# Cross-attention and feed-forward on eight cores: a padded rope product, another order of first loads, and a reordered score stage

**Trace summary.** One profiled execution on the slowest core, in us unless ns is written; L12 is line 12 of the kernel. 1 busy time (PEld: TensorE's weight loads), 2 busy tenths in 40 slices (PEclk: granted clock), 3 DMA queues, 4 the chain that ended last, 5 costly groups with the idle time before them and its releaser, 6 DMA issues.

```text
span 155.8 us, 2259 instructions; the slowest of 8 cores (142.3 to 155.8 us)
## 1 busy us (share of the span) xinstructions
PE 141.7 (91%) x816; PEld 131.7 (85%) x816; DVE 81.6 (52%) x197; ACT 59.6 (38%) x115; POOL 17.1 (11%) x28
## 2 busy tenths in 40 slices
PE   7980968999999999999999999999999899999950
PEld 7970969998999889798989999999998798898820
DVE  0006738766453423525167453643378588867771
ACT  3030026157877800201022889444540544334300
POOL 7000400022966000000000000000001200000000
PEclk9999699999999995555599999999999999999996
DMA  3999999254897778999999991000000000000003
GB/s 104 225 139 301 305 332 365 92 126 157 183 278 263 192 191 268 320 292 327 303 312 317 318 423 79 0 0 4 0 0 4 0 4 0 0 0 0 0 4 109
DMA packets 7620, 24.68 MB, mean 158 GB/s; under 512 B 1064, under 2 KB 2880, under 8 KB 7352
## 3 DMA queue, kind: packets, MB, share of 16 engines
q1 hardware_dynamic: 6760, 21.55, 43.8%
q0 software_dynamic: 416, 1.59, 4.7%
q10 hardware_dynamic: 432, 1.38, 3.1%
HBM read 22.58 MB, written 1.01 MB: 151 GB/s over the span
## 4 chain that ended last, share of the span: by engine, by line
PE 80%; DVE 7%; DMA 7%; issue 2%; POOL 1%; ACT 1%; POOLq 1%; DVEq 0%
PE ps L566 14%; PE ps L519 12%; PE ps L601 10%; DMA base<-row_base_dram 7%; PE ps L614 6%; PE ps L432 6%; PE ps L464 5%; PE ps L548 4%; PE ps L479 4%; PE ps L558 3%; PE ps L466 3%; PE ps L535 3%; PE ps L439 2%; PE ps L501 2%; PE ps L454 2%
## 5 line engine op out<-in xcount | busy, mean ns | idle before, releaser
L566 PE MATMUL ps<-out_head,w_o 128*128 128x200 f32 x128 | 24.0, 333 | 0.0
L566 PEld LDWEIGHTS ps<-out_head,w_o 128*128 128x128 f32 x128 | 21.9, 190 | 0.1
L601 PE MATMUL ps<-x_normT,ffn_hi 128*128 128x400 f32 (+1 forms) x96 | 17.9, 334 | 0.0
L439 PE MATMUL ps<-warm 128*128 128x200 f32 x74 | 16.6, 381 | 1.3 <-DVE warm L1079 1.1
L601 PEld LDWEIGHTS ps<-x_normT,ffn_hi 128*128 128x128 f32 x96 | 16.4, 189 | 0.8
L753 ACT ACTIVATE low_halves<-ffn_raw 128x1536 bf16<-128x1536 uint16 x11 | 16.2, 1476 | 0.2
L439 PEld LDWEIGHTS ps<-warm 128*128 128x128 f32 x74 | 14.9, 223 | 1.6 <-DVE warm L1079 1.1
L432 PE MATMUL ps<-w_kv,windows_ctx 128*128 128x192 f32 x48 | 9.9, 373 | 3.7 <-DVE windows_ctx L881 3.7
L432 PEld LDWEIGHTS ps<-w_kv,windows_ctx 128*128 128x128 f32 x48 | 9.5, 223 | 4.0 <-issue 4.0
L787 ACT ACTIVATE probT<-ps 72x640 f32<-72x640 f32 x5 | 3.5, 700 | 23.5 <-PE ps L535 23.5
L377 POOL TENSOR_TENSOR ln_rstd<-ln_var,ln_power 100x1 f32<-100x1 f32 x4 | 2.5, 635 | 84.4 <-DVE ln_var L893 84.4
(11 more groups left out here) (122 smaller groups left out, 231.3 us busy)
## 6 DMA issues: line engine op xcount, KB each, us to landing
ffn_raw<-ffn_w_dram SPq DMA_DIRECT2D x11, 768.0 KB, 21.5
w_o<-wo_dram SPq DMA_DIRECT2D x4, 768.0 KB, 6.6
w_uq_a<-uq_a_dram SPq DMA_DIRECT2D x2, 512.0 KB, 16.0
w_ukT<-ukT_dram SPq DMA_DIRECT2D x2, 512.0 KB, 16.8
w_o<-wo_dram SPq DMA_DIRECT2D x1, 1024.0 KB, 7.4
w_uv<-uv_dram SPq DMA_DIRECT2D x1, 1024.0 KB, 10.5
gathered<-windows SPq DMA_DIRECT2D x24, 36.0 KB
windows_ctx<-ctxT_dram ACTq DMA_DIRECT2D x1, 768.0 KB, 7.3
```

What stands on the lines that cost most here:

```text
L439: pe.matmul(bank(b, WARM), warm[:, 0:P], warm[:, :], start=True, stop=True)
L566: last = pe.matmul(bank(4 + m), wo[:, h, m * P:(m + 1) * P], oh[h % 2][:, :], start=(h == 0), stop=(h == H - 1), skip_group_check=True)
L601: last = pe.matmul(ps[:, which * LEAD + c % LEAD, 2 * LQ * seqs.start:2 * LQ * seqs.stop], wt[:, at:at + P], rounded_or(exact, x1T[:, k, s ...
```

**Timings so far.**

| what | before |
|---|---|
| time, median of 3 runs | 155.74 us (fastest 154.93) |
| profiled execution, its own time | 157.57 us |
| span of its slowest core, core 7 | 155.8 us |
| spans of the eight cores | 142.3 to 155.8 us |
| TensorE busy, core 7 | 141.7 us (91%) |
| VectorE, ScalarE, GpSimd busy | 81.6, 59.6, 17.1 us |
| mean granted TensorE clock, core 7 | 0.915 |

**Computes.**

```python
kv_c = kv @ W_kvc                                  # 361 x 128 a sequence
q_c = q @ W_dq                                     # 192 wide
q_nope, q_rope = q_c @ W_uq, _rope(q_c @ W_qr)     # 16 heads of 128, and of 64
k_nope, v, k_rope = kv_c @ W_uk, kv_c @ W_uv, _rope(kv_c @ W_kr)
scores = (q_nope . k_nope + q_rope . k_rope) / sqrt(192)
good = (k_ids <= seg) & (k_ids >= seg - 8)
attn = softmax(where(good, scores, -1e30))
x = x + (attn . v) @ W_o                           # q = layernorm(x)
x = x + ((silu(g * gate_s) * (u * up_s)) @ down_w.T) * down_s     # g, u from layernorm(x)
```

**Modification.** The rope operands get 128 rows, of which the upper 64 are zeroed once on GpSimd; the latent score products come ahead of the rope products. The fold weights become one tensor, loaded with half of context 0 through ScalarE's queue, while w_kv and the other half go first through SyncE's. VectorE does the sums of context 0 and the norm before the window indices. Score steps 3 and 4 stand back to back, the value copy is split between VectorE and ScalarE, values alternate between two pairs of PSUM banks, and the warm products are placed anew.

```diff
-("q_rope", [R, TOK, H], F32)          # and key_ropeT [R, WIN, KEYS]
+("q_rope", [P, TOK, H], F32)          # and key_ropeT [P, WIN, KEYS]
...
         def value_bank(s):
-            return 6 if s == STEPS - 2 else 4
+            return 4 + 2 * (s % 2)
+        def value_cols(s, g):
+            return value_bank(s) + g // VG, slice(g % VG * P, (g % VG + 1) * P)   # VG = 3
...
 sync:
-                load(wkr[:, :], "wkr", kr_in)
-                load(wkvcT[:, :], "wkvcT", kr_in)
                 load(wkv[:, :, :], "wkvc", wkv_in)
+                load_context(0, 1)
                 load(x[:, :, :], "x", x_in)
                 load(const[:, :], "const", c_in)
                 load(wdq[:, :, :], "wdq", dq_in)
-                load_context(1)
+                for half in range(2):
+                    load_context(1, half)
...
 gpsimd:
+                for n, rows in ((2, q_rope[R:P]), (3, k_rope[R:P])):
+                    pool.wait_ge(fill_ok, n)
+                    pool.memset(rows, 0.0).then_inc(fill_ok, 1)
+                pool.wait_ge(fill_ok, 4)
                 pool.wait_ge(power_ok, 1)
...
 tensor, scores(s):
-                        pe.wait_ge(r_act, H // 2)
-                        pe.wait_ge(r_dve, H // 2)
-                    for q, k in ((q_rope, k_rope), (q_lat, k_lat)):
+                    for q, k in ((q_lat, k_lat), (q_rope, k_rope)):
+                        if s == 0 and q is q_rope:
+                            pe.wait_ge(r_act, H // 2)
+                            pe.wait_ge(r_dve, H // 2)
...
 tensor, values(s):
-                    if s == STEPS - 1:
-                        pe.wait_ge(lat_ok, s - 1)
-                    elif 1 <= s < STEPS - 2:
-                        pe.wait_ge(lat_ok, s)
+                    if s >= 2:
+                        pe.wait_ge(lat_dve, s - 1)
+                        pe.wait_ge(lat_act, s - 1)
...
-                keep_warm(12, 7)
+                keep_warm(9, 7)
...
-                keep_warm(6, 7)
+                keep_warm(7, 7)
...
+                keep_warm(3, 7)
                 compress_queries()
...
                 scores(0)
-                for s in range(STEPS - 1):
-                    scores(s + 1)
-                    turn_probs(s)
-                    if s >= 1:
-                        values(s - 1)
-                values(STEPS - 2)
-                pe.wait_ge(s_red, STEPS - 1)
-                keep_warm(1, 1)
-                turn_probs(STEPS - 1)
-                keep_warm(3, 1)
-                values(STEPS - 1)
-                keep_warm(4, 1)
-                pe.wait_ge(lat_ok, STEPS)
+                scores(1)
+                turn_probs(0)
+                scores(2)
+                turn_probs(1)
+                values(0)
+                scores(3)
+                scores(4)
+                turn_probs(2)
+                values(1)
+                turn_probs(3)
+                values(2)
+                turn_probs(4)
+                values(3)
+                values(4)
+                keep_warm(1, 1)
+                pe.wait_ge(lat_dve, STEPS)
+                pe.wait_ge(lat_act, STEPS)
...
 scalar:
-                act.dma_start(ctxs[0].rearrange("p c k -> p (c k)"), a["ctxT"][0]).then_inc(ctx_in[0], 16)
+                act.dma_start(fold_in[:, :], a["fold"]).then_inc(kr_in, 16)
+                act.dma_start(ctxs[0][:, 0:KC // 2, :], a["ctxT"][0][:, 0:KC // 2, :]).then_inc(ctx_in[0][0], 16)
...
+                def take_values(s):      # groups 3 and 4 of a step; VectorE takes 0 to 2
+                    act.wait_ge(av_mm, s + 1)
+                    act.activation(o_lat[:, :, s * ST + VG * GQ:(s + 1) * ST],
+                                   ps[:, value_bank(s) + 1, 0:(SG - VG) * P].rearrange("p (t h) -> p h t", h=H),
+                                   ACT.Copy).then_inc(lat_act, 1)
...
 vector:
-                window_starts()
                 mean_rows(0)
...
                     normalise(0, s, xn)
+                window_starts()
+                take_norm((5, 6))
                 dve.wait_ge(c_in, 16)
                 rope_products(0)
                 rope_sum(0)
-                take_norm((5, 6))
                 mean_rows(1)
```

More of the change, by code:

```diff
@@ L53 @@
 SK = SG * GK
+VG = (SG + 1) // 2
 SPAN = GQ + 3
@@ L185, in build @@
             ("q_nope0", [P, TOK], F32), ("q_nope1", [P, TOK], F32), ("q_c", [P, TOK], F32), ("q_c_rest", [P, 2, TOK], F32R),
-            ("w_kv", [P, KC, ROW], F32), ("w_kvcT", [P, D], F32), ("w_kr", [P, R], F32), ("w_dq", [P, KC, 2 * P], F32),
+            ("w_kv", [P, KC, ROW], F32), ("w_fold", [P, D + R], F32), ("w_dq", [P, KC, 2 * P], F32),
             ("x_normT", [P, KC, TOK], F32),
@@ L193, in build @@
         tiles = overlay(early + windows, again + contexts, after_queries("raw", F32), after_queries("hi", F32R))
-        tiles.update(overlay([("q_lat", [P, TOK, H], F32), ("q_rope", [R, TOK, H], F32)],
+        tiles.update(overlay([("q_lat", [P, TOK, H], F32), ("q_rope", [P, TOK, H], F32)],
                              [("x_norm", [LQ, SEQS, D], F32)]))
@@ L200, in build @@
             [("rot_cos", [LQ, WIN, R], F32), ("rot_sin", [LQ, WIN, R], F32),
-             ("key_latT", [P, WIN, KEYS], F32), ("key_ropeT", [R, WIN, KEYS], F32)]
+             ("key_latT", [P, WIN, KEYS], F32), ("key_ropeT", [P, WIN, KEYS], F32)]
             + [(f"{n}{i}", shape, F32) for i in range(2) for n, shape in (
@@ L214, in build @@
         uq_2, qr_2, unused = tiles["uq_parts"], tiles["qr_parts"], tiles["unused"]
-        wkv, wkvcT, wkr, wdq, ukT = (tiles[n] for n in ("w_kv", "w_kvcT", "w_kr", "w_dq", "w_ukT"))
+        wkv, fold_in, wdq, ukT = (tiles[n] for n in ("w_kv", "w_fold", "w_dq", "w_ukT"))
+        wkvcT, wkr = fold_in[:, 0:D], fold_in[:, D:D + R]
         scaled = tiles["scaled"]
@@ L234, in build @@
         slow_in = [sem(f"slow_in{c}") for c in range(IC)]
-        ctx_in = [sem(f"ctx_in{s}") for s in range(SEQS)]
+        ctx_in = [[sem(f"ctx_in{s}{half}") for half in range(2)] for s in range(SEQS)]
         wo_in = [sem(f"wo_in{s}") for s in range(STEPS)]
@@ L255, in build @@
             "s_mm s_red s_in s_max s_sub s_exp s_sum s_inv s_pn pf_ok")
-        p_mm, pt_ok, av_mm, lat_ok = sems("p_mm pt_ok av_mm lat_ok")
+        p_mm, pt_ok, av_mm, lat_dve, lat_act = sems("p_mm pt_ok av_mm lat_dve lat_act")
         v_mm, oh_act, oh_dve, o_mm, o_last, y_act, y_dve, back_mm, x1_ok = sems(
@@ L321, in load_half, with load_context @@
                     sp.dma_start(w[:, hs, :], a[name][:, hs, :]).then_inc(done[i], 16)
-                def load_context(s):
-                    sp.dma_start(ctxs[s].rearrange("p c k -> p (c k)"), a["ctxT"][s]).then_inc(ctx_in[s], 16)
-                load(wkr[:, :], "wkr", kr_in)
-                load(wkvcT[:, :], "wkvcT", kr_in)
+                def load_context(s, half):
+                    cs = slice(half * KC // 2, (half + 1) * KC // 2)
+                    sp.dma_start(ctxs[s][:, cs, :], a["ctxT"][s][:, cs, :]).then_inc(ctx_in[s][half], 16)
                 load(wkv[:, :, :], "wkvc", wkv_in)
+                load_context(0, 1)
                 load(x[:, :, :], "x", x_in)
@@ L398, in _ @@
                 pool.memset(zero[:, :], 0.0).then_inc(zero_ok, 1)
-                for k in (k_lat, k_rope):
+                for k in (k_lat, k_rope[0:R]):
                     pool.memset(k[:, :, TOK:KEYS], 0.0).then_inc(fill_ok, 1)
@@ L521, in scores @@
                                              k[:, :, t0:t0 + SPAN], start=False,
-                                             stop=(q is q_lat and g == SG - 1), skip_group_check=True)
+                                             stop=(q is q_rope and g == SG - 1), skip_group_check=True)
                     last.then_inc(s_mm, 1)
@@ L540, in values @@
                     pe.wait_ge(gath[s], gathered(s))
-                    if s == STEPS - 1:
-                        pe.wait_ge(lat_ok, s - 1)
-                    elif 1 <= s < STEPS - 2:
-                        pe.wait_ge(lat_ok, s)
+                    if s >= 2:
+                        pe.wait_ge(lat_dve, s - 1)
+                        pe.wait_ge(lat_act, s - 1)
                     for g in range(SG):
-                        b, cols = prob_cols(value_bank(s), g)
+                        b, cols = value_cols(s, g)
                         last = pe.matmul(ps[:, b, cols], kvg[:, s * SG + g, 0:KVC], pt[s % 2][:, g * P:(g + 1) * P],
@@ L634, in _ @@
                 pe.wait_ge(warm_ok, 1)
-                keep_warm(12, 7)
-                pe.wait_ge(kr_in, 32)
+                keep_warm(9, 7)
+                pe.wait_ge(kr_in, 16)
                 for c in range(KC):
-                    last = pe.matmul(ps[:, 0, c * R:(c + 1) * R], wkvcT[:, c * P:(c + 1) * P], wkr[:, :],
+                    last = pe.matmul(ps[:, 0, c * R:(c + 1) * R], wkvcT[:, c * P:(c + 1) * P], wkr,
                                      start=True, stop=True)
                 last.then_inc(fold_mm, 1)
```

(72 more changed lines are left out.)

**Outcome.** Change in run time: -4.1%.

The changed kernel took 149.14 us (median; all but the longest of its runs lie at 148.5 to 149.5) against 155.9 us before: the ratio is 0.9587, with a 95% interval of 0.9506 to 0.9669. The profiled execution of the changed kernel took 149.32 us, with a span of 147.5 us on core 0.

The account below looks back on a forecast made before the run. The slowest core bounds the kernel, through its late front and half clock in the scores: 155.7 - 4 - 9.6 - 0.5 = 141.6, plus 1.9 for a short dip, gives 143.5 us, range 140 to 150.5.

Parts of the forecast that it names:

- TensorE's clock in the scores: Score stage: clock at 0.5 on core 7; staying up on all eight cores called likely, not certain, worth 9.6 us.
- one mix of waits and 64-row products: Score stage: latent products first and 128-row rope products remove this mix, after which the clock fell; part of the 9.6 us.
- The front: Before the scores: index chain moved off, fold weights, w_kv and context 0 earlier; core 7 gains about 4 us.
- The first table product: Front: expected near 11 to 12 us with no long gap ahead of it, instead of starting at 15.61 on core 7.
- the step from earlier tables to earlier windows: Front: unstated assumption that an earlier table carries through to the scores, within core 7's gain of about 4 us.
- The scores at full clock: Score stage: new tail and split value copy give about 0.5 us; 8 warm products become 1.
- Rope products with 128 rows have the same 99 columns and should cost the same: Score stage: padding the rope operands to 128 rows was expected to add no product time.
- a short dip: Some core, place not named: a brief clock fall left over, 1.9 us added because the time is a maximum over eight.
- a fall of the clock behind the scores: Behind the last scores: transposes and 72-row value products lose 9.6 us on one core, time stays 154; within 2% 0.10.

**Why the prediction was right in its direction and off in its terms.**

**The main cause** is TensorE's clock in the scores. Before, TensorE waited some 0.5 us behind the first mask product and then went on with products of 64 rows; on some cores the granted clock fell to 0.5 (1.2 GHz) some two to three microseconds after that wait, and the score stage of the slowest core took 35.4 us instead of 26.2. As the time is that of the slowest of eight cores, one such core is enough. The prediction put 9.6 us on this; 9.3 us is what the profile shows, more than the 8.3 us by which the slowest span fell in all (155.8 to 147.5). The mechanism was forecast, but as one mix of waits and 64-row products; the runs took it apart. With the zero rows alone on the kernel before, the wait staying, it took 149.5 us. With the order alone, at 64 rows and without the wait, it took 149.0. With two products of zeros in the wait, and nothing else changed, it took 149.9, a ratio of 0.956 to before. With both parts undone in the changed kernel the clock fell again, and its four runs took 150.6, 153.7, 158.3 and 166.3. In the profiles the clock fell in the scores on 4 of the 16 cores of the two kernels that have the wait and the 64-row products together, and on none of the 48 cores of the six others. So wait and half height have to come together, and any one remedy is enough to keep the clock up there.

The Trainium skill, "TensorE: Matmul & The Clock Gate", section "A second HAM failure mode: psum-queue depth-cycling", tells of a kernel whose frequent short idle times between groups of products let the clock go down and up again. The trace agrees in so far as here 0.5 us of idle time, a single one, stand ahead of the fall, and adds that the same wait ahead of products with 128 rows did not bring it about.

**The front** was to give 4 us on the core that was slowest, and gave 2.1 there (scores from 53.89 to 51.81). The first table product did come earlier, at 10.5 to 13.2 us on the eight cores instead of 12.9 to 16.8. The product for the queries, which needs the normalised rows (their input landed at 13.7 on core 0) and a copy that now stands behind 1.7 us of the index chain on VectorE, started on the core that was slowest at 20.09 instead of 23.77: up to there 3.7 us were won. The step that failed is the one from earlier tables to earlier windows, which the forecast took for granted. On three of the eight cores, this one among them, TensorE now waits 1.1 to 2.0 us for the gathered windows, a wait that no core had before. On the core that was slowest the gather of the windows started at 31.33, where it had started at 31.25, although the write of the table that it needs was issued at 21.02 instead of 23.23; why the write took longer, no run shows. On the fastest core nothing was won (first mask product at 49.50 before, 50.18 now). The clock still fell in the front on two of the eight cores, instead of six.

**The scores at full clock** were to give 0.5 us by the new tail and the split value copy; the stage became 3.1 us shorter (26.17 to 23.05). The order alone takes it to 26.05 us, the zero rows alone to 25.55; undoing the zero rows in the changed kernel costs 0.93 us. The remaining 2.1 us (26.05 - 23.98, order alone against all but the zero rows) come with the new tail: score steps back to back, fewer warm products, two engines at the value copy; no run tells these apart. But the stage is not the whole account. From the first mask product to the end of the kernel, a core whose clock held in the scores and the heads took 92.8 us before (core 6) and 91.9 with the change (core 2); with the rope products over 64 rows again, the rest as changed, it took 92.8 (core 1). So what the new tail takes out of the scores is lost again behind them, its net is about nothing, and the 0.9 us that stay are those of the zero rows, which the forecast put at nothing.

"Rope products with 128 rows have the same 99 columns and should cost the same" held, and was on the safe side: ten records take 1.33 us before and 1.28 to 1.36 us now. The Trainium skill, "TensorE: Matmul & The Clock Gate", section "Why this matters for your kernels", says that a single product over few rows takes as long as one over 128. The trace agrees: latent products over 128 rows and rope products over 64 rows took 1.36 us each in the kernel with the order alone.

**What the prediction lacked** is the price behind the scores, and this is its largest miss. It counted the split value copy as a gain and did not ask what else ScalarE had to do there. Before, ScalarE was done early and ran its two weight checks while TensorE was still busy with the last step. Now its last piece of the value copy comes first, the checks (1.7 us each) follow, and the copy of head 0 waits behind them: TensorE idles 2.0 to 2.6 us on every core, and on six of eight cores the first projection products ran longer than the 1.59 us they take at full clock, up to 3.0. From the first head to the end the slowest core takes 72.4 us instead of 66.5. With head 0 copied ahead of the checks the clock stayed up there, the kernel took 147.6 us, and its median core 141.7 instead of 144.7. The 5.9 us given back here and the 2 us that the front did not give outweigh the 2.6 us by which the score stage shrank beyond the forecast and the 1.9 us that the forecast had added for a short dip; so 149.1 us were measured and not the 143.5 that were predicted. The range of 140 to 150.5 held with some luck, as misses of both signs partly cancel. The forecast had named a fall of the clock behind the scores, but blamed transposes and 72-row value products; those ran at full clock on all eight cores, and what preceded the fall was the wait for ScalarE. Two cores had the same wait of 1.99 us and kept their clock.

Left open is why the same program, with the same wait on all eight cores, loses its clock in the scores on one core and not on another, and on other cores in the next run. The runs show how often, not which.

**What to carry to other kernels.**

When one core of several is much slower in the same program, compare its granted clock stage by stage before costing any instruction: here a wait of half a microsecond ahead of 64-row products decided 9 us on the slowest core. The cheapest remedy is to fill that one wait, and within the intervals it gave as much as the larger rewrite. When a stage gets shorter, count to the end of the kernel: here some two thirds of what the scores gained at full clock came back as a wait behind them. And when a copy is shared out to a second engine to save half a microsecond, look at what stands next in that engine's queue: checks that nobody waited for had become the head of the line.

**What the hardware showed unexpectedly.**

With the rope products over 64 rows, a group of ten score records and the group of the other kind behind it start 1.29 us apart; with 128 rows on both sides 1.20 us (latent at 52.40, rope at 53.60 in the changed kernel; 49.65 and 50.94 in the kernel with the order alone). Going from one height to the other seems to cost some 0.09 us a group, 0.9 us over ten groups, close to the 0.93 us by which the zero rows shorten the stage of the changed kernel; on the kernel before they shorten it by 0.6 us, so the figure a group is an estimate. The zero rows themselves cost GpSimd 4.4 us early on (2.76 and 1.62), where nothing waited for it.
